# Edges ranked by source in four runs, with ranking and summing placed between the message steps of a graph network

### What is the reference?

```python
h = x @ W_in2f
Wij = (ssp(f_ij @ W_f1 + b_f1) @ W_f2 + b_f2) * rcut_ij[:, None]   # ssp: softplus - log 2
agg = segment_sum(h[idx_j] * Wij, idx_i, 6250)                     # idx_j = dst, idx_i = src
x = layernorm(x + ssp(agg @ W_o1 + b_o1) @ W_o2 + b_o2)
```

### What was edited?

The columns are cut into four runs of 288, 448, 448 and 432 columns per partition. A run is a consecutive stretch of the `dst` order, and its messages go to a region of their own, sorted by `src` block within it. The prologue counts and ranks run 1 only, and the window table by `dst` comes from the sorted `dst` rather than from counts over 50 thresholds. The counts of run 2 are made in the prologue on ACT; its ranking, and the counts and ranking of runs 3 and 4, stand between the stages of the message loop (`RANK`, `COUNT`, in bodies of 8 steps). Once a run has been scattered, its units are read, classified, multiplied and added within later bodies, 12 units per body of 8 steps (`SUM_BODIES`); 420 of them go there, and `sum_messages` does the 192 that remain. There are 612 units instead of 451, since every run rounds up each of its blocks. `ps_filter` and `ps_hdst` go from two buffers to one each, and the sums have two PSUM buffers instead of four and six message buffers instead of eight. Weights are loaded through SP's queue instead of POOL's, and the copy of the filters goes through ACT's queue at the start. `h` is split by POOL and ACT instead of by POOL alone. The branch for edges that do not come in order moves into the prologue.

The core of the diff (prologue and table code mostly left out):

```diff
+PHASE_COLS = (288, 448, 448, 432)
+PHASES = len(PHASE_COLS)
+GAP = G4
+REGION = tuple(P * COL0[q] + GAP * q for q in range(PHASES + 1))
+UNITS = 12
+def phase_units(q):
+    most = (P * PHASE_COLS[q] - NBLK) // G4 + NBLK
+    return -(-most // UNITS) * UNITS
...
+NSTEP = NW2 // 2
+LAG = 4
+BODIES = NSTEP // BODY
+RANK = {1: (0, 7, 8), 2: (7, 14, 8), 3: (14, 27, 4)}
+COUNT = {2: (0, 7), 3: (7, 14)}
+SUM_BODIES = ((14, 24, 14), (28, BODIES, 18))
+HIDDEN = (BODIES - 18) * UNITS
...
+def hosted(u):
+    return range(u * UNITS // BODY, (u + 1) * UNITS // BODY)
...
 (prologue, DVE)
-            rank_buckets(nc, dve, t, hi_src[:, :], base["src"], pos[:, :], [fell[:, :].bitcast(U16), hi_next[:, :].bitcast(U16)],
-                         [next_i[:, :].bitcast(F32), hi_i[:, :].bitcast(F32)], rank_step)
+            rank_buckets(nc, dve, t, phase_cols(t.hi, 0), t.base, pos0[:, :], [m[:, :] for m in masks], [r[:, :] for r in runs], t.ranked[0])
...
 (messages)
-        ps_pre, ps_filter, ps_hdst = ([ps(f"{x}{u}", [P, STEP, P]) for u in range(2)] for x in ("ps_pre", "ps_filter", "ps_hdst"))
+        ps_pre, ps_filter, ps_hdst = [ps(f"ps_pre{u}", [P, STEP, P]) for u in range(2)], ps("ps_filter", [P, STEP, P]), ps("ps_hdst", [P, STEP, P])
+        z = Sums(nc, ctx, t, "early")
...
 (messages, SP: ahead of the first sums of a run)
+            def after_scatter(q):
+                done = (P * COL0[q + 1]) // G4 + NBLK // 2 + 2
+                for u in range(BODY):
+                    sp.wait_ge(scattered[u], 16 * STEP * uses(done, u))
...
 (messages, DVE)
-            steps(dve, N, (0, classify), (4, product), (3, softplus))
+            def mask_pair(q, pair, n):
+                wait(dve, t.ranked[q], 6 * pair)
+                for k in range(2):
+                    v.tensor_scalar(masks[k][:, 0:n], phase_cols(t.hi, q), t.bucket_ids[:, bass.ds(2 * pair + k, 1)], None, ALU.is_equal).then_inc(t.ranked[q], 1)
...
+            def iteration(m, u, m0):
+                j = m * BODY
+                step(j, u, N, [(0, classify)])
+                shift = sum_round(m0)
+                if shift is not None:
+                    for x in hosted(u):
+                        unit_step(m - shift, x, HIDDEN, (4, add), (0, locate), (1, classify_sum))
+                ranking = [(q, first, n) for q, (first, end, n) in RANK.items() if first <= m0 < end]
+                step(j, u, N, [(LAG, product)])
...
+                        mask_pair(q, pair, PHASE_COLS[q])
+                step(j, u, N, [(LAG - 1, softplus)])
...
+                        scan_pair(q, pair, PHASE_COLS[q])
+                    if u % every == every - 1:
+                        place_pair(q, pair, PHASE_COLS[q])
...
 (messages, PE)
-                wait(pe, hdst_ok, i - 1)
+                wait(pe, hdst_ok, i)
...
-                wait(pe, msg_ok, i - 1)
+                wait(pe, msg_ok, i)
...
-            steps(pe, N, (4, second_filter), (1, transposes), (2, first_filter))
+            def iteration(m, u, m0):
+                step(m * BODY, u, N, [(LAG, second_filter), (1, transposes), (2, first_filter)])
+                shift = sum_round(m0)
+                if shift is not None:
+                    for x in hosted(u):
+                        unit_step(m - shift, x, HIDDEN, (3, total))
```

More of the change, by code:

```diff
@@ L20 @@
 STEP = 4
+PHASE_COLS = (288, 448, 448, 432)
+PHASES = len(PHASE_COLS)
+COL0 = tuple(sum(PHASE_COLS[:q]) for q in range(PHASES + 1))
+WIDE = max(PHASE_COLS)
+GAP = G4
+REGION = tuple(P * COL0[q] + GAP * q for q in range(PHASES + 1))
+SPARE = REGION[PHASES]
+UNITS = 12
 def windows(rows, unit):
@@ L26, in windows @@
     return -(-most // unit) * unit
+def phase_units(q):
+    most = (P * PHASE_COLS[q] - NBLK) // G4 + NBLK
+    return -(-most // UNITS) * UNITS
 NW2 = windows(G2, 2)
-NW4 = windows(G4, 1)
-Q2, Q4 = -(-NW2 // P), -(-NW4 // P)
+Q2 = -(-NW2 // P)
+QS = 2
+UNIT0 = tuple(sum(phase_units(k) for k in range(q)) for q in range(PHASES + 1))
+NSUM = UNIT0[PHASES]
 FAR = 1.0e6
@@ new lines, in prologue @@
+        src_i, dstp_i, w_f = sb("src_i", [P, COLS], I32), sb("dstp_i", [P, COLS], I32), sb("w_f", [P, COLS])
+        dsts_i, dsts = dst_i, sb("dsts", [P, COLS])
+        fell, fell_n = sb("fell", [P, COLS], BF16), sb("fell_n", [P, 1])
+        pos0, masks = sb("pos0", [P, PHASE_COLS[0]]), [sb(f"mask{k}", [P, PHASE_COLS[0]], U16) for k in range(2)]
+        runs = [sb(f"run{k}", [P, PHASE_COLS[0]]) for k in range(2)]
+        junk = [sb(f"junk{k}", [P, WIDE], BF16) for k in range(4)]
+        junk_act = [sb(f"junk_act{k}", [P, WIDE], BF16) for k in range(2)]
@@ L178, in _ @@
[L178 to L196, removed]
@@ new lines, in _ @@
+            sp.dma_start(flat(t.src_sorted), flat(a["src"])).then_inc(copied, 16)
+            for b in range(0, XB, QUADS):
+                end = min(b + QUADS, XB)
+                sp.dma_start(x[:, b:end, :], a["x"][b * P:end * P, :].rearrange("(b p) d -> p b d", p=P)).then_inc(loaded["x"], 16)
+                if b == 0:
+                    sp.dma_start(t.weights[:, 0, :], a["W_in2f"]).then_inc(loaded["win"], 16)
+            sp.dma_start(flat(t.dst_sorted), flat(a["dst"])).then_inc(copied, 16)
@@ new lines, in _ @@
+            for k, w in enumerate((a["W_f2"], a["W_o1"], a["W_o2"], a["W_self"], a["W_nb"])):
+                sp.dma_start(t.weights[:, k + 1, :], w).then_inc(loaded["weights"], 16)
+            for k, v in enumerate((a["b_f2"], a["b_o2"])):
+                sp.dma_start(t.rows[:, k, :], v[None, :]).then_inc(loaded["weights"], 16)
+            for k, v in enumerate((a["gamma"], a["beta"], a["b_self"], a["b_nb"])):
+                sp.dma_start(t.gb[:, k, :], v[None, :].to_broadcast([P, D])).then_inc(loaded["weights"], 16)
@@ new lines, in _ @@
+            sp.dma_start(t.b_o1[:, :], a["b_o1"][:, None]).then_inc(loaded["weights"], 16)
+            for q in range(PHASES):
+                to = t.messages[REGION[q + 1] - GAP:REGION[q + 1], :].rearrange("(p k) d -> p (k d)", p=P)
+                sp.dma_start(to, zero_rows[:, :]).then_inc(zero_stored, 16)
+            pads = REGION[PHASES] - GAP - (ET - EDGES)
+            sp.dma_start(t.messages[pads:pads + G4, :].rearrange("(p k) d -> p (k d)", p=P), zero_rows[:, :]).then_inc(zero_stored, 16)
@@ new lines, in _ @@
+            rest = ET - EDGES - G4
+            sp.dma_start(t.messages[pads + G4:pads + G4 + rest, :], zero_rows[0:rest, 0:MSG]).then_inc(zero_stored, 16)
+            sp.wait_ge(tables_ready, 1)
+            for k in range(3):
+                sp.dma_start(t.ints_dram_dst[k, :].rearrange("(p q) -> p q", p=P), t.window_ints_dst[:, k, :]).then_inc(loaded["tables"], 16)
+            sp.dma_start(t.nodes_dram_dst.rearrange("(p q) -> p q", p=P), t.window_nodes_dst[:, :]).then_inc(loaded["tables"], 16)
@@ L198, in _ @@
+            sp.wait_ge(loaded["tables"], 64)
+            for k in range(3):
+                sp.dma_start(t.regs_dst[0:1, k, :], t.ints_dram_dst[k:k + 1, :]).then_inc(loaded["tables"], 16)
+            sp.dma_start(t.first_dst[:, :], t.nodes_dram_dst[None, :].to_broadcast([P, Q2 * P])).then_inc(loaded["tables"], 16)
+            sp.wait_ge(loaded["tables"], 128)
             sp.wait_ge(b2_ready, 1)
@@ L439, in _ @@
                     pool.sem_inc(t.ticks, 1)
-            pool.nop()
-def steps(eng, n, *stages):
-    def step(j, u):
-        for lag, stage in stages:
-            back = -(-(lag - u) // BODY) if lag > u else 0
-            j0, u0 = j - BODY * back, u - lag + BODY * back
-            if isinstance(j0, int) and not 0 <= j0 + u0 < n:
-                continue
-            stage(j0, u0)
-    most = max(lag for lag, _ in stages)
-    first, last = BODY - (-most // BODY) * BODY, n - n % BODY
-    for j in range(0, first, BODY):
-        for u in range(BODY):
-            step(j, u)
-    with eng.Fori(first, last, BODY) as j:
-        for u in range(BODY):
-            step(j, u)
-    for i in range(last, n + most):
-        step(i // BODY * BODY, i % BODY)
+                with pool.Fori(0, COLS // GROUP) as j:
+                    cols = bass.ds(j * GROUP, GROUP)
+                    pool.dma_start(meta16[:, :, :], t.meta_by_dst.rearrange("(p c) k -> p c k", p=P)[:, cols, :]).then_inc(fall_out, 16)
+                    pool.wait_ge(fall_out, 64 * j + 16)
+                    pool.sem_inc(t.ticks, 1)
+                    g.tensor_copy(w16[:, :], meta16[:, :, 0]).then_inc(taken, 1)
+                    g.tensor_copy(src16[:, :], meta16[:, :, 1]).then_inc(taken, 1)
+                    g.tensor_copy(dst16[:, :], meta16[:, :, 2]).then_inc(taken, 1)
+                    pool.wait_ge(taken, 3 * j + (5 * (COLS // GROUP) + 3))
+                    pool.sem_inc(t.ticks, 1)
+                    for to, came in ((t.w_sorted, w16), (t.src_sorted, src16), (t.dst_sorted, dst16)):
+                        pool.dma_start(to[0:ET].rearrange("(p c) -> p c", p=P)[:, cols], came[:, :]).then_inc(fall_out, 16)
```

(235 more changed lines are left out.)

772 lines of the change are left out of this document (462 added, 310 removed).

### Where does the old version spend its time?

The page is one execution under the profiler, slowest core; times in us unless marked ns, Lnnn a source line. Parts: engine busy times, 40 slices in busy tenths (PEclk is TensorE's granted clock), DMA queues, the critical chain, the costliest instruction groups (busy, mean ns, idle before and its releaser), DMA issues. The chain is left out here.

```text
span 5502.1 us, 122372 instructions
## 1 busy us (share of the span) xinstructions
PE 3873.8 (70%) x29142; PEld 3479.3 (63%) x29143; DVE 3460.9 (63%) x13278; ACT 2318.1 (42%) x5463; POOL 3456.9 (63%) x3537
## 2 busy tenths in 40 slices
PE   1105777877777777777699977777777777777772
PEld 1104666767776666667699766666666666666662
DVE  8996555555555555555688676565666666666657
ACT  3424555555555555555577532222222222222221
POOL 4604777777777777777100047777777777777771
PEclk9557888888889889888899878888888888888875
DMA  5002222222222222222688522222222222222242
GB/s 179 0 0 68 61 62 62 62 61 62 62 62 62 62 62 62 61 62 60 197 266 266 151 55 54 54 54 54 54 54 54 54 54 54 54 54 54 54 49 33
DMA packets 675814, 404.54 MB, mean 74 GB/s; under 512 B 541975, under 2 KB 561985, under 8 KB 675380
## 3 DMA queue, kind: packets, MB, share of 16 engines
q1 hardware_dynamic: 565668, 177.98, 15.2%
q0 software_dynamic: 110096, 225.97, 15.0%
HBM read 280.28 MB, written 139.81 MB: 76 GB/s over the span
## 5 line engine op out<-in xcount | busy, mean ns | idle before, releaser
L666 POOL DMA_INDIRECT messages<-msg,place x1708 | 1655.8, 969 | 756.5 <-issue 504.2
L979 POOL DMA_INDIRECT xg<-x_nodes,source x1708 | 1626.5, 952 | 530.2 <-issue 513.0
L1070 PE MATMUL ps_l<-xg,ewT 128*128 128x129 f32 x3416 | 597.2, 327 | 581.7 <-DMA xg<-x_nodes,source 554.9
L1070 PEld LDWEIGHTS ps_l<-xg,ewT 128*128 128x128 f32 x3416 | 500.6, 224 | 683.9 <-issue 683.7
L1112 ACT COPY ewT<-ps_ewT 128x512 f32<-128x512 f32 x427 | 249.9, 585 | 1540.4 <-PE ps_ewT L1060 1532.7
L611 PE MATMUL ps_filter<-weights,act 128*128 128x128 f32 x3416 | 549.2, 309 | 464.3 <-DVE act L560 461.0
L611 PEld LDWEIGHTS ps_filter<-weights,act 128*128 128x128 f32 x3416 | 457.4, 208 | 590.7 <-DVE act L560 588.9
L1051 PE MATMUL ps_w<-ident,meta_l 128*128 128x128 f32 x3416 | 758.2, 350 | 8.8 <-DVE other L1007 8.8
L1051 PEld LDWEIGHTS ps_w<-ident,meta_l 128*128 128x128 f32 x3416 | 668.9, 243 | 48.3 <-DVE other L1007 9.2
L553 DVE TENSOR_TENSOR place<-outside,meta 128x4 int32<-128x4 f32 x427 | 73.7, 173 | 903.9 <-DMA messages<-msg,place 903.4
L592 PE MATMUL ps_pre<-filtT,w 128*128 128x128 f32 x3416 | 589.6, 327 | 0.0
(11 more groups left out here) (262 smaller groups left out, 6695.2 us busy)
## 6 DMA issues: line engine op xcount, KB each, us to landing
msg_in<-messages SPq DMA_DIRECT2D x451, 258.0 KB, 3.2
messages<-msg,place POOLq DMA_INDIRECT x1708
xg<-x_nodes,source POOLq DMA_INDIRECT x1708
f_ones<-filters_by_dst SPq DMA_DIRECT2D x854, 20.0 KB
filters_by_dst<-in_edge_attr SPq DMA_DIRECT2D x1, 16160.0 KB, 61.8
meta<-meta_by_dst SPq DMA_DIRECT2D x854, 4.0 KB
meta_l<-meta_by_dst SPq DMA_DIRECT2D x854, 4.0 KB
x_nodes<-in_x SPq DMA_DIRECT2D x4, 832.0 KB, 11.6
```

The lines of the kernel that those rows point to most:

```text
L666: pool.indirect_dma_start(t.messages, bass.IndirectOffsetOnAxis(ap=place[u][:, k:k + 1], axis=0), msg[u][:, k, :], None).then_inc(scattere ...
L979: pool.indirect_dma_start(xg[u][:, k, 0:D], None, t.x1_dram, bass.IndirectOffsetOnAxis(ap=source[u][:, k:k + 1], axis=0)).then_inc(gathere ...
L1070: last = nc.tensor.matmul(ps_sum[b][:, at:at + MSG], share[b][:, k, :], xg[u][:, k, :], start=(k % K == 0), stop=(k % K == K - 1))
```

### How fast was the old version?

| what | value |
|---|---|
| time, median of 3 runs | 5498.46 us (5490.72 to 5504.52) |
| profiled execution: its own time, its span | 5503.7 us, 5502.1 us |
| PE (TensorE) busy | 3873.8 us, 70% |
| DVE (VectorE) busy | 3460.9 us, 63% |
| ACT (ScalarE) busy | 2318.1 us, 42% |
| POOL (GpSimd) busy | 3456.9 us, 63% |
| scatter of messages, POOL | 1708 issues, 1655.8 us busy, 756.5 us idle before them |
| products of the sums, PE | 3608 matmuls, 435.1 us busy |

### What happened to the run time?

Run time went up by 3.5%.

The changed kernel takes 5689.25 us (median of 4 runs, 5684.70 to 5694.04), against 5499.10 us of the kernel before (4 runs, 5490.72 to 5504.52): a ratio of 1.0347 with a 95% interval of 1.0329 to 1.0365. It is slower by about 190 us. The profiled execution took 5686.81 us, with a span of 5685.3 us.

What follows compares the result with a forecast made beforehand. The prediction took DVE to bound the prologue, POOL's scatters the message loop and PE the sums: 5498 us, less 532 saved in prologue and sums, plus 165 given back in the loop, about 5130 us, range 4980 to 5290.

Steps and rivals of the forecast that it cites:

- 5.5 us for a hosting step: Message loop: each of the 280 steps hosting sums was put at 5.5 us, 112 us given back in all.
- The sum of work: Message loop, a step hosting 1.5 units: PE 4.97 us at full clock, DVE 5.0 us, against POOL's 5.10 us.
- strongest adverse case: Message loop: single buffers and in-order waits chain DVE and PE, 7.1 us a hosting step, 5525 us; slower 0.05.
- 52 us for ranking and stops: Message loop: 0.2 us more in each of the first 112 steps (22 us) and 30 us of stops between runs.
- The prologue was put at 185 us: Prologue: with only the first 288 columns ranked ahead of the loop, 185 us instead of 460.
- The 192 units at the end: Sum stage after the loop: 192 units at 0.99 us each, 190 us instead of 447.
- 5.3 us forecast: Message loop, first 112 steps: 0.2 us more a step than POOL's 5.10 us.
- 275 us: Prologue: 275 us saved by ranking only the first run ahead of the loop.
- 165 us: Message loop: about 165 us given back, as 112 + 22 + 30.
- 257 us: Sum stage after the loop: 257 us saved, with 420 of 612 units moved into the loop.

### Why was the prediction wrong?

Forecast was 5130 us, faster, and the change measured 5689.25 us against 5499.10 us, 190 us slower. The main cause is the order of the instructions on DVE and ACT around the hosted sums (units of the sum that are placed inside the message loop). With it a message step that hosts sums took 7.24 us instead of 5.09 us, because the engines waited for each other and none was full. Moving the sums behind the product and softplus on DVE, and the copy of `ps_hdst` to the front on ACT, with nothing else changed, brought the hosting step to 5.20 us and the time to 5161.18 us.

**The step that failed: 5.5 us for a hosting step.** The prediction added up the work of each engine in such a step, found PE and DVE just below POOL's pace of 5.1 us, and allowed 0.4 us for waits; 280 steps gave 112 us. At the measured pace they lost 280 x (7.24 - 5.09) = 602 us. The sum of work was sound: with the order mended, PE was busy 746.51 / 153.75 = 4.86 us a step at a granted clock of 1.00, where the prediction had put 4.97 us (its own terms, 3.5 and 1.44, give 4.94). What it lacked was the order in which each engine does its work. It had named the outcome as its strongest adverse case, 7.1 us a hosting step by single buffers and in-order waits, at 5525 us, and gave slower a chance of 0.05. The pace of that case came about; the time came out higher because that sum left out its own 52 us for ranking and stops, and because of the terms below.

**Two waits made it, and each was shown alone.**

- DVE adds a hosted product to `sums` ahead of the step's own `msg` and `act`. In a step with two units, PE makes that product at the end of the same iteration, so DVE stood 4.6 us, and PE then stood 1.3 us for `msg`. With the sums moved behind them alone, the kernel took 5429.98 us and a step 6.27 us.
- ACT empties `ps_hdst` behind a copy that waits for PE's transposition of the same iteration. With one buffer instead of two, PE stood about 1 us a step ahead of the products into it, 98.2 us over 110 steps. Little of that was the copy itself: PE's load of two block addresses stands behind the wait in its program, and the products began 0.99 us after the copy's end. With the copy moved ahead alone, wait and load ran ahead of the products, and the kernel took 5363.34 us and a step 6.04 us.

"The engines are independent processors", says the Trainium skill ("Trainium Architecture — The Big Picture", What this means for kernel authors), one blocking another only through a semaphore placed between them. The trace agrees: DVE's 4.56 us stop in the add ended with PE's product, and PE's 1.30 us after it ended with DVE's `msg`.

**The single buffers were not the cause by themselves.** The prediction blamed them in its adverse case. With the two moves both `ps_filter` and `ps_hdst` still had one buffer, and PE's waits for them were gone. With no sums in the loop, a step took 5.06 us with the same single buffers. Whether second buffers would have cured the old order was not tried.

**Hosting itself hid nothing.** With all 612 units summed after the loop, the kernel took 5607.59 us, 82 us less than with 420 of them in it. Each hosted unit cost (7.24 - 5.09) / 1.5 = 1.43 us, more than the 1.22 us that a unit took by itself afterwards.

**Two terms were too small.** The prologue was put at 185 us and ends, with the first scatter, at 240 us. DVE waited 40.6 us in it for the columns of `src`. Their load was issued at 74 us, since SP stood 53.18 us in the issue of one load of weights, while the copies of the filters through ACT's queue ran, and only then issued copies that the load of `src` waits for:

```profile
3.33 53.18 SPq L237 DMA_DIRECT2D weights<-in_W_in2f  x1
...
76.43 0.53 DVE L523 TENSOR_SCALAR next_i<-src_i 128x288 int32<-128x288 int32 x1 [40.57 <-DMA src_i<-src_sorted]
```

Whether the copies of the filters held SP was not tried. The 192 units at the end took 1.35 us each and not the 0.99 us of the kernel before, which is another 69 us. DVE waits there for the loads, 59.2 us in a window of 200 us, where it was 10.4 us in 360 us before. The groups of the changed kernel, 3060 to 3260 us:

```profile
L1182 DVE TENSOR_TENSOR local_src_late<-msg_in_late,first_src 128x4 f32<-128x4 f32 x150 | 24.4, 162 | 62.8 <-DMA msg_in_late<-messages 59.2 <-PE ps_sum_late L1236 0.5 <-issue 0.2
```

That six buffers of messages instead of eight cause these waits was not tried.

**What held.** POOL's scatters do set the pace where nothing else stands in the way: 5.06 us a step with no sums hosted, 5.20 us with them and the order mended. Ranking between the steps cost little: 5.43 us a step where it stands alone, against 5.3 us forecast. Stage by stage in the two profiled executions (5685.3 us against 5502.1 us): the prologue saved 229 us and not 275 us, the loop, from first to last scatter, gave back 638 us and not 165 us, and the sums after it saved 203 us and not 257 us. That is 46 + 473 + 54 us more than forecast. The rest, which the change leaves as it is, was 22 us shorter; it took between 2371 and 2397 us in the six profiles of this case.

### What carries over to other kernels?

When work is interleaved into a loop whose engines run in program order, adding up busy times gives only the floor. For each wait that is added, look at what stands behind it on that engine, and whether the engine waited for needs any of that to go on. Put the instruction whose input comes latest (here the add to the sums) last in the iteration, and the one that frees a single buffer (here the copy of `ps_hdst`) ahead of any wait for the engine that fills it. Look also at what a waiting engine still has to do once it is released: here PE's load of addresses stood behind the wait and made most of the 1 us. A stretch in which no engine is full, after one that was, is the sign of such a ring.

### What did the runs show that was not expected?

PE's own time in a hosting step fell when the waits went: 614.90 / 110.5 = 5.56 us at a granted clock of 0.94 in the changed kernel, 4.86 us at 1.00 with both moves, for the same matmuls. A mean of 1.00 means that the higher of the two levels (2.4 GHz) was granted throughout the stretch. So the stops cost PE twice, as idle time and as slower work. The clock does not follow idle time alone. The same windows with the sums moved alone, and with the copy of `ps_hdst` moved alone:

```profile
1600.00:2400.00 800.00, 658.89 (x5865) 573.11 (x5863) 538.94 (x2235) 474.91 (x1147) 496.28 (x510) 1.00 0.45 113
1600.00:2400.00 800.00, 696.74 (x6089) 635.64 (x6089) 551.22 (x2313) 509.88 (x1190) 525.01 (x530) 0.92 0.47 118
```

PE was idle longer in the first, yet its clock was 1.00 there and 0.92 in the second. PE's wait for `msg` was gone in the first and stayed in the second; that this wait is what lowers the clock is not shown. Nor is the clock the whole of the slower work: at 1.00, PE was busy 658.89 / 127.5 = 5.17 us a step in the first, against 4.86 us with both moves.

In the stretch with ranking alone, a scatter took POOL longer: 1056 ns on average against 969 ns in the loop before, and the step 5.43 us against 5.09 us, while POOL still waited for little but its own issue. Groups, 300 to 800 us, of the changed kernel:

```profile
L1141 POOL DMA_INDIRECT messages<-msg,place x368 | 388.7, 1056 | 112.8 <-issue 95.7 <-DVE msg L869 17.1
```

Most of them took what they took before: 74 were over 1 us, at 1.43 us on average, and the others 0.96 us. Of the long ones 64% overlapped with one of DVE's ranking scans, of the others 13%. What lengthens them was not tried. The Trainium skill ("Trainium Architecture — The Big Picture", What this means for kernel authors) names a pair of ports that DVE and GpSimd share, and which one of them locks for itself; no run here shows whether that is the reason.
